# The last six chunks of rows gathered at the start, normalised at blocks 44 and 45, and the dot products taken off GpSimd

### What is the reference?

```python
h = relu(layernorm(x))
z = h @ W.T
logits = z[src] @ a_src + z[dst] @ a_dst + edge_attr @ a_e
e = leaky_relu(logits, 0.2)
alpha = exp(e - segment_max(e, dst)[dst]) / segment_sum(exp(...), dst)[dst]
out = x + segment_sum(alpha[:, None] * z[src], dst)
```

### What does the change do?

- The last six chunks (`LX`) are gathered out of x by GpSimd in the prologue into tiles of their own, `last_rows`. Their rows are measured on VectorE at the start of block 44 (`last_spread`), the root is taken by ScalarE, `last_roots` ends block 44, ScalarE normalises them in block 45 and VectorE forms their s at its end (`last_dots`). The final block then waits for these in place of six gathers from the table.
- GpSimd forms no s any more: group 3 is divided as groups 0 to 2 are, and group 4 gives four tiles to TensorE (before: none), with its tiles in another order and its rows stored in another split.
- The raw rows of block 0 have tiles of their own ahead of the slots, so blocks 1 to 4 use the four slots and GpSimd starts with two blocks' room (`pool.sem_inc(slot_free, 2)`).
- Two copies into PSUM at the start of the blocks go from VectorE to ScalarE; the tests on the sorting take fewer instructions; `d` of four more tiles comes with TensorE's product and is not formed by VectorE afterwards.

```diff
-    NP, ON_PE, ON_POOL = 2, 4, 3
-    FROM_POOL = 3
+    NP, ON_PE, FIRST_ON_PE = 2, 4, 3
...
-        late_d = [NT * k + j for k in range(NS) for j in range(in_group[k]) if k == NS - 1 or not ON_POOL <= j < ON_POOL + ON_PE]
+        late_d = [NT * k + j for k in range(NS) for j in range(in_group[k]) if not FIRST_ON_PE <= j < FIRST_ON_PE + ON_PE]
...
-                    pool.wait_ge(uv_bc_kept, 1)
-                    dots(3)
+                    pool.wait_ge(end_kept, 1)
+                    for j in range(LX):
+                        pool.indirect_dma_start(out=last_rows[:, j, 0:F], **on_row(x, end_index[:, j:j + 1])).then_inc(last_gathered, 16)
...
-                    pool.sem_inc(slot_free, 1)
+                    pool.sem_inc(slot_free, 2)
...
+                    if k.i is None and k.c == AT_LAST:
+                        act.wait_ge(last_var, 1)
+                        nc.scalar.activation(last_ln["std"], last_ln["var"], ACT.Sqrt).then_inc(last_std, 1)
...
+                    if k.i is None and k.c == AT_LAST + 1:
+                        act.wait_ge(last_shift, 1)
+                        for j in range(LX):
+                            nc.scalar.activation(last_rows[:, j, 0:F], last_rows[:, j, 0:F], ACT.Relu, bias=last_ln["shift"][:, j:j + 1],
+                                                 scale=last_ln["rstd"][:, j:j + 1]).then_inc(last_h, 1)
...
                         elif again:
-                            dve.wait_ge(gathered[s], 16 * (G * ((NB - 1) // UNROLL) + IN_LAST - HEAD))
+                            dve.wait_ge(last_s, LX)
...
+                    if k.i is None and k.c == AT_LAST:
+                        last_spread()
                     if not is_again(k):
                         divisors(k)
...
+                    if k.i is None and k.c == AT_LAST:
+                        last_roots()
+                    if k.i is None and k.c == AT_LAST + 1:
+                        last_dots()
+
+                def last_spread():
+
+                    v = last_ln
+                    dve.wait_ge(last_gathered, 16 * LX)
+                    for j in range(LX):
+                        nc.vector.bn_stats(last_stats[:, j, :], last_rows[:, j, 0:F]).then_inc(last_measured, 1)
...
+                def last_dots():
+
+                    for j in range(LX):
+                        dve.wait_ge(last_h, j + 1)
...
+                        nc.vector.tensor_tensor_reduce(product[:, j % 2, :], last_rows[:, j, 0:F], uv_bc[:, 0, :], 1.0, 0.0,
+                                                       ALU.mult, ALU.add, last_rows[:, j, S:S + 1]).then_inc(last_s, 1)
...
-                    nc.vector.tensor_copy(ae_ps, ae_bc[:]).then_inc(ae_kept, 1)
-                    nc.vector.tensor_copy(iota_ps, iota[:]).then_inc(iota_kept, 1)
```

More of the change, by code:

```diff
@@ L86, in gnn_kernel @@
     assert NS == 5
-    behind_pe = list(range(ON_POOL + ON_PE, NT))
-    dve_columns = [list(range(ON_POOL)) + behind_pe] * FROM_POOL + [behind_pe] * (NS - 1 - FROM_POOL) + [list(range(in_group[NS - 1]))]
+    behind_pe = list(range(FIRST_ON_PE + ON_PE, NT))
+    dve_columns = [list(range(FIRST_ON_PE)) + behind_pe] * (NS - 1) + [[NT - 2] + [j for j in range(in_group[NS - 1] - 1) if not FIRST_ON_PE <= j < FIRST_ON_PE + ON_PE]]
+    column = lambda k, j: j if k < NS - 1 else (j - 1) % in_group[k]
+    turn_of = lambda k, j: j if k < NS - 1 else (j + 1) % in_group[k]
+    assert in_group[NS - 1] == NT - 1 and TALL == NT * (NS - 1) + NT - 2
     dve_upto = [sum(len(c) for c in dve_columns[:k]) for k in range(NS + 1)]
@@ L136, in gnn_kernel @@
         gathered = [sem(f"gathered{s}") for s in range(UNROLL)]
-        all_rows = sb("gathered_rows", [FULL, EX + UNROLL * G, ROW], F32)
-        rows = all_rows[:, EX:].rearrange("p (s g) f -> p s g f", g=G)
+        all_rows = sb("gathered_rows", [FULL, G + UNROLL * G, ROW], F32)
+        rows = all_rows[:, G:].rearrange("p (s g) f -> p s g f", g=G)
+        slot = lambda block: (block - 1) % UNROLL
         GX = G + EX
-        raw_at = lambda c: EX + c if c < G else c - G
-        raw_order = [raw_at(c) for c in range(GX)]
         extra_in = sem("extra_in")
+        HEAD = 9
+        LX = NC - G * (NW - 1) - HEAD
+        last_rows = sb("last_rows", [FULL, LX, ROW], F32)
+        last_gathered = sem("last_gathered")
+        last_stats = sb("last_stats", [CH, LX, 6], F32)
+        last = {k: sb(f"last_{k}", [CH, LX], F32)[:] for k in (
+            "gap", "gap2", "total", "sq", "sq_all", "var", "std", "inv", "ratio", "step", "rstd", "shift")}
         hs = rows[:, 1:UNROLL].rearrange("p s g f -> p (s g) f")
@@ L216, in gnn_kernel @@
             first_in = sem("first_in", ctx)
+            end_set = sem("end_set", ctx)
+            end_in = sem("end_in", ctx)
+            end_cast = sem("end_cast", ctx)
+            end_turned = sem("end_turned", ctx)
+            end_kept = sem("end_kept", ctx)
             first_cast = sem("first_cast", ctx)
@@ L287, in store, with store_rest @@
                     def store(t, upto):
[L289 to L293, removed]
+                        sp.dma_start(table_tiles[:, t:upto, :], hs[:, t:upto, :]).then_inc(table_out, 16)
+                    def store_rest():
+                        for p, n in rest_parts:
+                            at = QN * TALL + p
+                            sp.dma_start(table[at:at + n, :], hs[p:p + n, TALL, :]).then_inc(table_out, 16)
                     sp.dma_start(first_src[:], src[0:GX * CH].rearrange("(g p) -> g p", p=CH)).then_inc(first_in, 16)
@@ L324, in _ @@
                         sp.wait_ge(dots_made, dve_upto[k + 1])
-                        if k >= FROM_POOL:
-                            sp.wait_ge(pool_dots, k + 1 - FROM_POOL)
                         store(NT * k, NT * k + NT)
-                    for j, upto in ((0, GRP), (GRP, in_group[NS - 1])):
-                        sp.wait_ge(dots_made, dve_upto[NS - 1] + upto)
-                        store(NT * (NS - 1) + j, NT * (NS - 1) + upto)
+                    sp.wait_ge(dots_made, dve_upto[NS - 1] + 1)
+                    store_rest()
+                    sp.wait_ge(s_kept, NS)
+                    sp.wait_ge(dots_made, dve_upto[NS])
+                    store(NT * (NS - 1), TALL)
                     sp.wait_ge(pads_out, 32)
@@ L352, in cast @@
                         pool.wait_ge(rows_in[s], 32)
-                        pool.wait_ge(h_made, NT)
+                        pool.wait_ge(h_made, 2 * NT)
                         nc.gpsimd.tensor_copy(rows_f[:, s], listed[:, s]).then_inc(rows_cast[s], 1)
[L356 to L369, removed]
                     def raw_rows(c):
-                        pool.indirect_dma_start(out=all_rows[:, raw_at(c), 0:F], **on_row(x, first_index[:, c:c + 1])
+                        pool.indirect_dma_start(out=all_rows[:, c, 0:F], **on_row(x, first_index[:, c:c + 1])
                                                 ).then_inc(gathered[0] if c < G else extra_in, 16)
@@ L420, in turn @@
                     def turn(k, q):
-                        wait(pe, h_made, k.times(NT, ON_POOL + 2 * q + 2))
+                        wait(pe, h_made, NT * k.c + turn_of(k.c, FIRST_ON_PE + 2 * q + 1) + 1)
                         for t in range(2):
@@ L462, in one @@
                             turn_w()
+                            pe.wait_ge(end_cast, 1)
+                            pe.wait_ge(first_kept, 1)
+                            nc.tensor.transpose(turn_ps[:, NP, GX:GX + LX], end_f[:], ident[0:LX, 0:LX]).then_inc(end_turned, 1)
                     for k in range(NS):
-                        if k + 1 < NS:
-                            one(Step(k))
+                        one(Step(k))
                         if k == 2:
@@ L486, in relu @@
                             wait(act, shift_made, k.times(1, 1))
-                        nc.scalar.activation(hs[:, NT * k.c + j, 0:F], x_all[:, bass.ds(k.times(NT, j), 1), :]
-                                             .rearrange("p a f -> p (a f)"), ACT.Relu,
-                                             bias=shift[:, k.c, j:j + 1], scale=rstd[:, k.c, j:j + 1]).then_inc(h_made, 1)
+                        c = column(k.c, j)
+                        nc.scalar.activation(hs[:, NT * k.c + c, 0:F], x_all[:, NT * k.c + c, :], ACT.Relu,
+                                             bias=shift[:, k.c, c:c + 1], scale=rstd[:, k.c, c:c + 1]).then_inc(h_made, 1)
                     def move(k, q):
@@ L505, in one @@
                             relu(k, j)
-                            if j in (ON_POOL + 3, ON_POOL + 5) and k.c + 1 < NS:
-                                move(k, (j - ON_POOL - 3) // 2)
+                            if j in (FIRST_ON_PE + 3, FIRST_ON_PE + 5):
+                                move(k, (j - FIRST_ON_PE - 3) // 2)
                             if j == 4 and k.c:
@@ L578, in edges @@
                         rel = rel_all[:].rearrange("p (k g) -> p k g", g=G)
[L579 to L591, removed]
```

(107 more changed lines are left out.)

58 lines of the change are left out of this document (36 added, 22 removed).

### What does the profiler show before the change?

One profiled execution on the slowest core, in us unless ns is written; L12 is line 12 of the kernel. 1 busy time (PEld: TensorE's weight loads), 2 busy tenths in 40 slices (PEclk: granted clock), 3 DMA queues, 4 the chain that ended last, 5 costly groups with the idle time before them and its releaser, 6 DMA issues.

```text
span 1099.2 us, 16932 instructions
## 1 busy us (share of the span) xinstructions
PE 868.3 (79%) x4810; PEld 701.0 (64%) x4810; DVE 815.2 (74%) x2653; ACT 495.3 (45%) x741; POOL 800.5 (73%) x858
## 2 busy tenths in 40 slices
PE   5504888788788788888788788888878878879787
PEld 4503676676676676666667666666667667667566
DVE  7888786786786786776787687687678677678684
ACT  5649543543543543543453353353354354345331
POOL 7557577777777777777777777777777777777771
PEclk9999999899899899889988989988989989898989
DMA  9876457567556557556656656656655755665741
GB/s 328 311 173 178 145 161 203 160 162 200 159 161 198 160 162 200 159 156 178 185 156 177 186 156 169 195 157 170 192 157 160 196 164 160 180 181 161 200 117 52
DMA packets 173432, 192.99 MB, mean 176 GB/s; under 512 B 124207, under 2 KB 138203, under 8 KB 172894
## 3 DMA queue, kind: packets, MB, share of 16 engines
q0 software_dynamic: 39888, 109.80, 36.1%
q1 hardware_dynamic: 133518, 82.89, 25.8%
HBM read 179.53 MB, written 13.09 MB: 175 GB/s over the span
## 4 chain that ended last, share of the span: by engine, by line
DVE 43%; PE 30%; issue 17%; ACT 5%; DVEq 1%; ACTq 0%
DVE wts L1316 32%; PE acc L1050 23%; PE z_ps L1087 3%; ACT agg L1217 2%; PE turned_bank L1079 2%; PE turn_bank L1065 1%; DVE o L1365 1%; DVE fall L1272 1%; DVE ef_a L1281 1%; DVE product L1472 1%; ACT ex L1207 1%; ACT gathered_rows L1201 1%; DVE raw_stats L1486 1%; DVE leaky L1423 1%; DVE den L1329 1%
## 5 line engine op out<-in xcount | busy, mean ns | idle before, releaser
L1002 POOL DMA_INDIRECT gathered_rows<-node_table,index x806 | 762.9, 946 | 265.5 <-issue 242.5
L1050 PE MATMUL acc<-gathered_rows,wts 128*128 128x257 f32 x2758 | 722.1, 419 | 133.9 <-DVE wts L1316 121.2
L1050 PEld LDWEIGHTS acc<-gathered_rows,wts 128*128 128x128 f32 x2758 | 565.2, 211 | 246.6 <-DVE wts L1316 132.9
L1316 DVE TENSOR_SCALAR wts<-held_ps,rel,ex 128x128 f32<-128x128 f32 x1340 | 431.5, 400 | 14.2 <-ACT ex L1207 13.9
L1182 ACT ACTIVATE apart<-dst_bc,id_now 128x2176 bf16<-128x2176 int16 x147 | 184.2, 1315 | 11.0 <-DMA dst_wide<-in_dst 7.7
L1190 ACT ACTIVATE is_dst<-apart,one_col 128x2176 bf16<-128x2176 bf16 x147 | 184.2, 1315 | 3.2 <-PE d_ps L1030 0.9
L1405 DVE TENSOR_TENSOR_SCAN fwd<-cut,turn_bank 17x191 f32<-17x191 f32 x50 | 27.0, 540 | 181.9 <-PE turn_bank L1065 181.9
L1207 ACT ACTIVATE ex<-below 128x17 f32<-128x17 f32 x50 | 10.9, 218 | 276.6 <-DVE below L1426 230.2
L1217 ACT ACTIVATE agg<-acc,den 128x256 f32<-128x256 f32 x48 | 22.7, 473 | 243.1 <-DVE den L1329 243.1
L1281 DVE TENSOR_TENSOR ef_a<-ef,held_ps 128x1088 f32<-128x1088 f32 x49 | 62.0, 1265 | 0.0
L1293 DVE TENSOR_REDUCE ee<-ef_a 128x17 f32<-128x1088 f32 x49 | 62.0, 1265 | 0.0
(11 more groups left out here) (149 smaller groups left out, 458.5 us busy)
## 6 DMA issues: line engine op xcount, KB each, us to landing
dst_bc<-dst_pad SPq DMA_DIRECT2D x49, 544.0 KB
ef<-in_edge_attr SPq DMA_DIRECT2D x48, 544.0 KB
gathered_rows<-node_table,index POOLq DMA_INDIRECT x806
x_now<-in_x SPq DMA_DIRECT2D x48, 128.0 KB
out<-o SPq DMA_DIRECT2D x48, 128.0 KB
x_all<-in_x SPq DMA_DIRECT2D x9, 640.0 KB, 12.6
node_table<-gathered_rows SPq DMA_DIRECT2D x4, 1290.0 KB
dst_wide<-in_dst SPq DMA_DIRECT2D x47, 17.0 KB
```

The costliest lines, as they stand in the source:

```text
L1002: pool.indirect_dma_start(out=rows[:, s, j, :], **on_row(table, index[:, s, j:j + 1])).then_inc(done, 16)
L1050: mm = nc.tensor.matmul(acc[:, w.c % 2, 0:F + 1], wts[:, n, :], row_at(w, chunk), start=(n == first), stop=(n == last))
L1316: ins = nc.vector.tensor_scalar(wts[:, n, :], ids[:, at:at + WN], rel[:, h, b:b + 1], ex[:, h, b:b + 1], ALU.is_equal, ALU.mult)
```

### What were the times without the change?

| | |
|---|---|
| median of three runs | 1100.11 us (1100.07 to 1101.74) |
| the profiled execution: its time, its span | 1101.0 us, 1099.2 us |
| busy: PE, DVE, ACT, POOL | 79%, 74%, 45%, 73% of the span |
| chain that ended last, by engine | DVE 43%, PE 30%, issue 17%, ACT 5% |
| gathers out of the table (L1002) | 806, 946 ns each, 242.5 us idle between them put down to "issue" |
| the same, waiting for a free slot (PEq L1057) | 8.8 us in 9 times, the longest 6.4 us |
| mean granted clock of TensorE | 0.92 |

### What was predicted before the run?

The prediction took a loop through VectorE and TensorE, not GpSimd, as the bound. Added work of 6.5 us less 2.3 us at the start made about 4 us; with a little taken off, it forecast 1103.6 us, range 1099.8 to 1107.0 us.

### Faster or slower?

The edit cost 0.79% of the run time.

| | before | after |
|---|---|---|
| median of four runs | 1100.92 us (1100.07 to 1102.32) | 1109.96 us (1108.79 to 1112.65) |
| ratio | | 1.0079, 95% interval 1.0060 to 1.0098 |
| profiled execution: its time, its span | 1101.0, 1099.2 us | 1112.65, 1110.5 us |
| busy: PE, DVE, ACT, POOL | 79, 74, 45, 73% | 79, 74, 45, 72% |
| gathers out of the table | 806 | 800 |

The change made the kernel 0.8% slower. The averages over the span don't show where: they are the same. The profiled execution of after is its slowest of four, so its span is 11.3 us longer where the medians differ by 9.0 us.

A forecast was written before the change was run, and what follows sets the result against it.

The forecast's parts named there:

- the sum: Whole kernel: 6.5 us added less 2.3 us saved, about 4 us slower; chance of slower by over 0.2%: 0.62.
- the work in the loop: VectorE, blocks 44 and 45: measuring 2.0 us, small operations 1.2 and 1.2 us, dot products 2.1 us; about 6.5 us more.
- a shorter start: VectorE's stream at the start: dot products, copies and joined tests saved, less 0.5 us for new operations; about 2.3 us gained.
- GpSimd isn't the bound: In the blocks: VectorE waited for gathered rows only 1.5 us, so six gathers fewer and more room buy almost nothing.
- ScalarE's added root and activations: On ScalarE: six activations of 0.5 us each and one root fall in its idle time.
- The other side: Blocks 44, 45: TensorE behind VectorE hides two thirds of added work, about 1098.5 us; faster by over 0.2%: 0.16.

### Why was the prediction wrong?

The direction and the main mechanism, added VectorE work in the loop that paces the kernel, were right. The step that failed is the sum: 6.5 us for the work in the loop, with a part of it hidden behind TensorE and nothing for TensorE's own slower products after its pause, less 2.3 us for a shorter start. The work cost 7.4 us with nothing hidden, and the start gave back 0.9 us in the profiled execution. 1103.6 us was forecast, with 1107.0 us as the upper end, and 1109.96 us measured; with 7.4 and 0.9 us the sum would have been 1107.4 us, and some 2.5 us stay open.

**The main cause.** The change is slower because VectorE measures, normalises and multiplies the last six chunks' rows ahead of the divisors at blocks 44 to 46, in the loop that paces the kernel (divisor, `agg`, TensorE's turning and sums, scans, weights, next divisor). With these instructions kept and VectorE's part only moved into its wait for TensorE, ahead of the scans of blocks 44 to 46, the kernel took 1100.37 us instead of 1109.96 us; with the end gathered from the table again and the added work gone it took 1099.22 us, against 1100.82 us for the kernel before beside them.

**Right: GpSimd isn't the bound.** The prediction said that six gathers fewer and more room buy almost nothing, as VectorE waited for gathered rows only 1.5 us. With the six gathers put back at the end the kernel is no slower than with them in the prologue and the work in the wait (1099.22 against 1100.37 us). The larger room at the start was not changed by itself in any run. That ScalarE's added root and activations fall in its idle time was right too: with the work in the wait ScalarE still waited 2.10 and 1.00 us for the divisor in the two blocks where they stand.

**Mis-sized: the work in the loop.** The prediction charged 6.5 us. VectorE's three pieces took 5.83 us (2.91, 0.90, 2.02), somewhat less, as the small operations on 6 columns took 0.9 us in each of the first two pieces and not the 1.2 us that they had taken on 25 columns. It then expected that some of this would fall where TensorE is the later engine. The opposite happened: nothing was absorbed, and the measuring kept TensorE idle for 3.42 us, after which ten products took 3.60 us instead of 2.33 us at a granted clock of 0.54 to 0.60. The three blocks lost 7.4 us. Moving the measuring alone into the wait took 2.94 us off block 44 and 1.48 us off block 45, and 5.2 us off the median. That such a cost exists was to be seen before: in block 46 of the old kernel TensorE stood idle for 3.52 us ahead of the same turning, and the ten products behind it took 3.54 us. It was left out of the sum.

**Wrong: the start gives back 2.3 us.** The prediction counted the instructions taken from VectorE's stream (four late dot products, one in the prologue, two copies, the joined tests) as time gained. In the prologue VectorE did get there 2.1 us sooner, and then waited 1.99 us for four tiles' products that the change had given to TensorE; its flag came at 52.56 us against 52.59 us. ScalarE waited 2.62 us for the same products with its casts of src behind them and ended the prologue at 53.76 us, 1.2 us later than its last engine had ended it before. With the casts put ahead of that wait the prologue ended at 53.11 us. Only what was taken off after the prologue counted: the raw rows' measuring began 11.87 us after the first instruction of the blocks (57.58 to 69.45 us), before 13.71 us (56.70 to 70.41 us), so 1.8 us less. The first `agg` was 0.92 us earlier, as the blocks' code began 0.9 us later in that execution. In other executions it came out otherwise: 2.5 and 2.6 us earlier with the end from the table and with the work in the wait, 0.7 us earlier with the casts first, and 0.4 us later with only the measuring in the wait, where ten products ahead of it took 3.79 us instead of 2.33 us. That 2.5 and 2.6 us lie near the forecast 2.3 us is luck: in those two the gap from the last engine's end of the prologue to the blocks' first instruction was 1.9 us, and before it was 4.1 us (3.8 us in after), so 2.2 us of their gain are this gap, which the prediction did not count. Where the gap is long, the waits put ScalarE's first instruction of the blocks down to TensorE's sequencer; why that comes later in some executions stays open.

**Not in the sum at all: how often the low clock meets the chain.** Between blocks 2 and 43 the profiled execution of after lost 4.8 us against that of before. Now and then TensorE's stretch at 1.2 GHz falls on the products that VectorE waits for (3.79 us instead of 2.33 us for ten), which costs about 2.5 us each time; after had six such places and before four. They aren't shown to belong to the change: five was the count with the end from the table and with the casts first, four with all work in the wait and with the measuring there. The runs of one kernel spread over 3.4 to 9.3 us, a size that such counts would give, but only one execution of each kernel was profiled. So of the 9.0 us between the medians 7.4 us are shown in the three blocks; a start worth 0.9 us takes some off, and the other 2.5 us, in a median of only four runs, may be such places, but no run shows it. Block 47 has no part in it, as it took 20.32 us before and after. It is a part of what the two kernels without work in the loop gained on after: there it took 18.76 and 18.64 us, as TensorE had idled 1.76 us in block 46 and not 4.00 us and did the ten products in 2.33 and 2.34 us and not in 4.02 us.

**The other side.** The strongest way to a faster kernel was that TensorE is behind VectorE at blocks 44 and 45 and so hides two thirds of the work. It was not behind: it was the one that waited, 3.42 us in block 44 and 2.73 us in block 45.

### What carries over to other kernels?

Where two engines pace each other in a loop, look up where each of them waits for the other, and put added work there and not ahead of the value that the other engine wants next: the same 5.8 us of VectorE cost 7.4 us in their three blocks in one place (9.6 us between the medians) and nothing measurable against the kernel before in the other. Work on the loop costs its own time, and here it cost 1.5 us more, as TensorE, left idle for 3.4 us, did its next products at 1.2 GHz. And work taken off the busiest engine of a prologue counts only up to the end of the engine that finishes last, which a shift of work can move later, as here through TensorE's products to ScalarE's casts.

### What did the runs show of the hardware?

- The granted clock in the records can't be taken alone. In the prologue the records of before say 1.00 throughout and those of after mostly 0.50 from 17 us on, but the same 16 small products took 3.58 us in both (begun at 19.13 and 18.72 us). So the mean clock (0.92 and 0.876) differs by the records' first stretch and says nothing about these two times: from 130 to 1050 us it is 0.91 in both. The four runs of after say the same, 0.876, 0.913, 0.878 and 0.877 for 1112.65, 1111.10, 1108.79 and 1108.83 us. Durations of the same instruction are the surer sign.
- With a loop of 20.55 us the stretch at 1.2 GHz falls on the waited-for products in pairs of blocks some 6 to 10 blocks apart; each costs about 2.5 us, and the number of pairs (4, 5 or 6) set the time of the 41 blocks from block 2 to 43 (854.3 to 854.6, 857.0 and 859.5 us).
- A switch of ScalarE's function table (1.28 us) where ScalarE had to wait 2.1 us and more for VectorE behind it cost nothing; the next activation began 0.01 to 0.02 us behind the load.
